# Two narrow attentions joined into one phase of sixteen blocks, with their loads fetched ahead and the router's order changed

## The diff under test

- The load phase is gone. X is loaded in 8 blocks, block 0 as the first transfer; the identity and the self attention's weights are loaded by transfers that ScalarE issues at the same time.
- Both attentions run in one phase: blocks 0 to 7 are the self attention, 8 to 15 the cross attention, with shared tiles and PSUM banks. Block 8 follows block 7 in the pipeline. The cross attention's weights, its first contexts, the plan's constants and the expert weights are queued behind X at the start.
- For block 0 the spreading of the keys over the heads is split between GpSimd and VectorE, and GpSimd clears VB before its first power. The bias row and query tables of the cross attention are made in block 6.
- The router's transposes stand ahead of the third unit's weighing of the values, and its last two blocks use the free score banks. The router's bias is added once in `plan_phase`.

```diff
-        run_phase(nc, load_phase, k)
-        run_phase(nc, narrow_attention_phase, k, cross=False)
         with ExitStack() as mixture:
             prepare_mixture(nc, k, mixture)
-            run_phase(nc, narrow_attention_phase, k, cross=True)
+            run_phase(nc, narrow_attention_phase, k)
...
+        def is_cross(nb):
+            return nb >= NB if isinstance(nb, int) else looped[0]
+        def run_loops(eng, prologue, step, epilogue):
+            prologue()
+            step(0, 0, prev=False, nxt=2)
+            looped[0] = False
+            with eng.Fori(0, NB // 2 - 2) as i:
+                for q in range(1, 3):
+                    step(i * 2 + q, q % 2, prev=True, nxt=2, rel=0)
+            for blk in range(NB - 3, NB + 2):
+                step(blk, blk % 2, prev=True, nxt=2)
+            looped[0] = True
+            with eng.Fori(1, NB // 2 - 1) as i:
+                for q in range(2):
+                    step(i * 2 + (NB + q), q, prev=True, nxt=2, rel=i * 2 + q)
+            for blk in range(ALL - 2, ALL):
+                step(blk, blk % 2, prev=True, nxt=ALL - 1 - blk)
+            epilogue()
...
         @block.sync
+            load_x(0)
+            for i, (_, staged, name) in enumerate(narrowed):
+                sp.dma_start(staged[:], d[name]).then_inc(staged_in[i // 2], 16)
+                if i == 1:
+                    for nb in range(1, 3):
+                        load_x(nb)
+            for nb in range(3, NB):
+                load_x(nb)
+            w = "L0_xattn_"
+            for dst, name in ((wk[1], "wkT"), (wq[1], "wqT"), (wo[1], "woT"), (bq, "bq"), (bk, "bk"), (bv, "bv"),
+                              (bo, "bo"), (temp, "temp"), (wv[1], "wvT")):
+                sp.dma_start(dst[:], d[w + name]).then_inc(weights[1], 16)
+            sp.dma_start(rw[:], d["L0_ffn_router_w"]).then_inc(weights[1], 16)
+            load_ctx(NB)
+            load_ctx(NB + 1)
+            for dst, name in k.plan_constants:
+                sp.dma_start(dst[:], d[name]).then_inc(k.plan_in, 16)
+            for dst, name in ((k.gate_w, "gate_w"), (k.up_w, "up_w"), (k.down_w, "down_w")):
+                sp.dma_start(dst[:], d[f"L0_ffn_{name}"]).then_inc(k.w_loaded, 16)
...
         @block.gpsimd
             def prologue():
                 nc.gpsimd.memset(minus_half[:], -0.5).then_inc(half_set, 1)
-                pool.wait_ge(half_set, 1)
-                power(0)
                 nc.gpsimd.memset(VB[:], 0.0).then_inc(v_zeroed, 1)
...
+                pool.wait_ge(half_set, 1)
+                power(0)
...
         @block.tensor, in step
+                    if u == 2 and routed:
+                        pe.wait_ge(x_done, blk)
+                        turn_x2(rel - 2, p, G_ps)
...
                     weigh_values(blk, u, p)
-                    if cross and u == 2 and later(blk, 2):
-                        turn_x2(blk - 2, p)
...
         @block.tensor, in epilogue
+                turn_x2(NB - 2, 0, S_ps[0][:, 0, :])
+                pe.wait_ge(l_ready, NB - 2)
+                turn_o(ALL - 1, 1)
+                logits(NB - 2, S_ps[0][:, 1, :])
+                project_o(ALL - 1)
+                turn_x2(NB - 1, 1, S_ps[1][:, 0, :])
+                logits(NB - 1, S_ps[1][:, 1, :])
...
         @block.scalar, in prologue
+                act.dma_start(k.ident[:], d["c_ident"]).then_inc(ident_in, 16)
+                for dst, name in ((wk[0], w + "wkT"), (wq[0], w + "wqT"), (of_head, "c_of_head"), (wv[0], w + "wvT"),
+                                  (wo[0], w + "woT")):
+                    act.dma_start(dst[:], d[name]).then_inc(weights[0], 16)
...
         @block.vector
+            def spread_half(nb):
+                dve.wait_ge(kT_ready, 1)
+                dve.wait_ge(weights[0], 16 * N_WEIGHTS[0])
+                src = KT[:].rearrange("c (b t) -> c b t", t=T)
+                for h in range(HALF // 2, HALF):
+                    last = nc.vector.tensor_scalar(KX[:, 0, :, h * T:(h + 1) * T], src, of_head[:, h:h + 1], None, ALU.mult)
+                last.then_inc(kx_halved, 1)
...
 plan_phase, VectorE
-            dve.wait_ge(loaded, 96)
+            dve.wait_ge(k.plan_in, 16 * len(k.plan_constants))
+            chained(tt(LG[:], LG[:], k.router_b[:].unsqueeze(1).broadcast_to([P, NU, NE]), ALU.add))
```

More of the change, by code:

```diff
@@ L109, in run_blocks_third, with narrow_attention_phase @@
     epilogue()
[L112 to L138, removed]
+def narrow_attention_phase(nc, k):
     UB = 4
     NB = NU // UB
+    ALL = 2 * NB
     BB = 2 * UB
@@ L152, in sb @@
         def sb(name, shape, dt=F32):
-            return ctx.enter_context(nc.sbuf_tensor(f"{n}_{name}", shape, dt))
+            return ctx.enter_context(nc.sbuf_tensor(f"n_{name}", shape, dt))
         def ps(name, shape):
-            return ctx.enter_context(nc.psum_tensor(f"{n}_{name}_ps", shape, F32))
+            return ctx.enter_context(nc.psum_tensor(f"n_{name}_ps", shape, F32))
         def sem(name):
[L159 to L164, removed]
+            return nc.alloc_semaphore(f"n_{name}")
+        narrowed = [(dst, sb(f"staged_{name}", list(dst.shape)), name)
+                    for dst, name in ((k.causal_keys, "c_causal_keys"), (k.causal_queries, "c_causal_queries"),
+                                      (k.identb, "c_ident"), (k.of_batch, "c_of_batch"))]
+        wq = [sb(f"wq{i}", [P, C]) for i in range(2)]
+        wk = [sb(f"wk{i}", [P, C]) for i in range(2)]
+        wv = [sb(f"wv{i}", [P, 2, C // 2]) for i in range(2)]
+        wo = [sb(f"wo{i}", [P, C]) for i in range(2)]
         bq = sb("bq", [P, 1])
@@ L197, in narrow_attention_phase @@
         G_ps = ps("G", [P, 512])
[L199 to L221, removed]
+        rw = sb("rw", [P, NE])
+        stats2 = sb("stats2", [P, UB, 6])
+        mv2 = sb("mv2", [P, UB, 2])
+        var2_eps = sb("var2_eps", [P, UB])
+        rstd2 = sb("rstd2", [P, UB])
+        centre2 = sb("centre2", [P, UB])
+        xn2 = sb("xn2", [P, 2, UB, C])
+        x2T = sb("x2T", [P, TOK])
+        stats2_done = sem("stats2_done")
+        var2_ready = sem("var2_ready")
+        rstd2_ready = sem("rstd2_ready")
+        centre2_ready = sem("centre2_ready")
+        xn2_ready = sem("xn2_ready")
+        kept = [sem("kept0"), sem("kept1")]
+        x2T_ps = sem("x2T_ps")
+        x2T_ready = sem("x2T_ready")
+        l_ps = sem("l_ps")
+        l_ready = sem("l_ready")
+        staged_in = [sem("causal_in"), sem("later_in")]
+        causal_ready = sem("causal_ready")
+        ident_in = sem("ident_in")
+        x_in = [sem(f"x_in{b}") for b in range(NB)]
+        weights = [sem("weights0"), sem("weights1")]
+        one_row_in = sem("one_row_in")
         ctx_in = [sem("ctx_in0"), sem("ctx_in1")]
@@ L256, in narrow_attention_phase, with rows_of, run @@
         passed = sem("passed")
-        N_WEIGHTS = 10 if cross else 5
+        N_WEIGHTS = (5, 10)
         block = ctx.enter_context(nc.Block())
+        looped = [False]
+        def is_cross(nb):
+            return nb >= NB if isinstance(nb, int) else looped[0]
+        def rows_of(nb):
+            return nb % NB if isinstance(nb, int) else nb
+        def run(eng, prologue, step, epilogue):
+            prologue()
+            step(0, 0, prev=False, nxt=2)
+            looped[0] = False
+            with eng.Fori(0, NB // 2 - 2) as i:
+                step(i * 2 + 1, 1, prev=True, nxt=2)
+                step(i * 2 + 2, 0, prev=True, nxt=2)
+            for blk in range(NB - 3, ALL):
+                step(blk, blk % 2, prev=True, nxt=min(2, ALL - 1 - blk))
+            epilogue()
+        def run_loops(eng, prologue, step, epilogue):
+            prologue()
+            step(0, 0, prev=False, nxt=2)
+            looped[0] = False
+            with eng.Fori(0, NB // 2 - 2) as i:
+                for q in range(1, 3):
[8 more added lines that the diff above has]
+                step(blk, blk % 2, prev=True, nxt=ALL - 1 - blk)
+            epilogue()
         def later(number, least):
@@ L270, in _ @@
         def _(sp):
[L271 to L281, removed]
@@ L296, in step @@
[L296 to L300, removed]
-                    keep_rows(blk - 2)
[L303 to L310, removed]
+            x_blocks = d["x"].rearrange("(u r) t d -> (r t) u d", r=2)
@@ new lines, in load_x, with load_ctx @@
+            def load_x(nb):
+                sp.dma_start(k.X[:, nb * UB:(nb + 1) * UB, :], x_blocks[:, nb * UB:(nb + 1) * UB, :]).then_inc(x_in[nb], 16)
+            def load_ctx(nb):
+                sp.dma_start(ctxT[:, nb % 2, :], d["ctxT"][:, (nb - NB) * TOK:(nb - NB + 1) * TOK]).then_inc(ctx_in[nb % 2], 16)
+            def keep_rows(nb):
+                i = nb - NB
+                sp.wait_ge(xn2_ready, i + 1)
+                rows = k.xn_rows[i * TOK:(i + 1) * TOK, :].rearrange("(u t) c -> t u c", t=P)
+                sp.dma_start(rows, xn2[:, i % 2]).then_inc(kept[i % 2], 16)
@@ new lines, in _ @@
```

(123 more changed lines are left out.)

204 lines of the change are left out of this document (98 added, 106 removed).

## The program it belongs to

```python
x = x + _L0_attn_ref(_layernorm(x), W_qkv, W_proj)            # causal, 16 heads of 8
x = x + _L0_xattn_ref(_layernorm(x), ctx, ctx, Wq, bq, ...)   # 16 heads of 8, temperature
x = x + _L0_ffn_ref(_layernorm(x), router_w, router_b, ...)   # 8 experts, top 2
x = x + _L1_attn_ref(...)                                     # not touched
x = x + _L1_xattn_ref(...)                                    # not touched
x = x + _L1_ffn_ref(...)                                      # not touched
...
# in _L0_ffn_ref
logits = jnp.einsum('bth,eh->bte', x, router_w) + router_b
topv, topi = jax.lax.top_k(logits, 2)
```

## Where the time went without the edit

| what | value |
|---|---|
| time, median of 3 runs | 1235.03 us (1230.79 to 1235.48) |
| the profiled execution | 1229.36 us, its span 1227.6 us |
| TensorE (PE) busy | 1029.2 us, 84% of the span |
| VectorE (DVE) busy | 856.3 us, 70% |
| ScalarE (ACT) busy | 589.2 us, 48% |
| GpSimd (POOL) busy | 567.9 us, 46% |
| PE busy, granted clock, 0 to 10 us | 0.00 us, 1.00 |
| the same, 10 to 20 us | 0.83 us, 1.00 |
| the same, 170 to 180 us | 9.18 us, 1.00 |
| the same, 180 to 190 us | 3.45 us, 0.60 |
| the same, 190 to 200 us | 2.53 us, 0.50 |
| the same, 200 to 210 us | 7.58 us, 0.50 |
| the same, 360 to 370 us | 10.00 us, 0.83 |
| the same, 390 to 400 us | 4.71 us, 0.50 |

### One profiled run, no edit

One profiled execution on the slowest core, in us unless ns is written; L12 is line 12 of the kernel. 1 busy time (PEld: TensorE's weight loads), 2 busy tenths in 40 slices (PEclk: granted clock), 3 DMA queues, 4 the chain that ended last, 5 costly groups with the idle time before them and its releaser, 6 DMA issues. The chain is left out here.

```text
span 1227.6 us, 38912 instructions
## 1 busy us (share of the span) xinstructions
PE 1029.2 (84%) x14835; PEld 832.0 (68%) x14836; DVE 856.3 (70%) x2046; ACT 589.2 (48%) x980; POOL 567.9 (46%) x713
## 2 busy tenths in 40 slices
PE   2999994899996289999995699999999999967464
PEld 1566662566665289999994578888888888846113
DVE  2787763687862764444442699999999999768576
ACT  1566551666653016666662244444444444447445
POOL 3334213425330023333322588888888887623104
PEclk9999995998986559999998799999999999956555
DMA  3000006000000001111123000000000000041002
GB/s 92 2 2 1 1 2 240 19 19 18 26 10 27 9 11 49 48 47 48 47 45 107 10 14 12 11 11 11 11 13 11 11 11 2 2 104 53 0 1 69
DMA packets 33371, 37.59 MB, mean 31 GB/s; under 512 B 6344, under 2 KB 26507, under 8 KB 32908
## 3 DMA queue, kind: packets, MB, share of 16 engines
q1 hardware_dynamic: 28942, 27.64, 7.5%
q0 software_dynamic: 4352, 8.92, 2.9%
HBM read 27.63 MB, written 8.91 MB: 30 GB/s over the span
## 5 line engine op out<-in xcount | busy, mean ns | idle before, releaser
L1206 POOL DMA_INDIRECT e_x<-xn_rows,e_where x72 | 68.1, 946 | 182.0 <-DVE e_where L1187 115.0
L1176 DVE COPY e_y<-e_Y_ps 128x128 f32<-128x128 f32 x72 | 21.0, 292 | 110.8 <-PE e_Y_ps L1143 110.8
L1363 POOL TENSOR_TENSOR a_E<-a_E,a_rsum 128x512 f32<-128x512 f32 x64 | 66.6, 1041 | 53.1 <-DVE a_rsum L1727 53.1
L331 POOL TENSOR_SCALAR a_KX<-a_KT,a_of_head 128x512 f32<-128x512 f32 x64 | 42.9, 691 | 86.6 <-ACT a_KT L569 86.6
L1095 ACT ACTIVATE e_gate_here<-m_gate_w 128x512 f32 x72 | 45.4, 630 | 68.1 <-PEq L85 43.9
L1133 PE MATMUL e_G_ps<-e_xT,e_gate_here 128*128 128x128 f32 x576 | 77.8, 279 | 0.0
L1133 PE MATMUL e_U_ps<-e_xT,e_up_here 128*128 128x128 f32 x576 | 77.0, 277 | 0.0
L1143 PE MATMUL e_Y_ps<-m_down_w,e_hT 128*128 x576 | 76.0, 275 | 0.2 <-DVE e_hT L1194 0.2
L1611 ACT ACTIVATE a_OT<-a_VQ_ps 128x512 f32<-128x512 f32 x64 | 38.2, 598 | 75.5 <-PE a_VQ_ps L1507 75.5
L1133 PEld LDWEIGHTS e_G_ps<-e_xT,e_gate_here 128*128 128x128 f32 x576 | 71.7, 196 | 0.0
L1133 PEld LDWEIGHTS e_U_ps<-e_xT,e_up_here 128*128 128x128 f32 x576 | 71.1, 194 | 0.0
(11 more groups left out here) (310 smaller groups left out, 2866.5 us busy)
## 6 DMA issues: line engine op xcount, KB each, us to landing
slot_out<-e_y SPq DMA_DIRECT2D x72, 64.0 KB, 1.6
x_ctxT<-in_ctxT SPq DMA_DIRECT2D x8, 256.0 KB, 3.2
m_gate_w<-in_L_ffn_gate_w SPq DMA_DIRECT2D x1, 2048.0 KB
m_up_w<-in_L_ffn_up_w SPq DMA_DIRECT2D x1, 2048.0 KB
m_down_w<-in_L_ffn_down_w SPq DMA_DIRECT2D x1, 2048.0 KB
xn_rows<-x_xn SPq DMA_DIRECT2D x8, 256.0 KB, 2.3
t_ctxT<-in_ctxT SPq DMA_DIRECT2D x8, 256.0 KB, 3.6
t_ctxK<-in_ctxK SPq DMA_DIRECT2D x8, 256.0 KB, 4.8
```

The costliest lines, as they stand in the source:

```text
L1206: nc.gpsimd.indirect_dma_start(out=x[:, j, :], out_offset=None, in_=k.xn_rows, in_offset=bass.IndirectOffsetOnAxis(ap=where[:, j, :], axis ...
L1363: nc.gpsimd.tensor_tensor(e, e, rsum[:, g % 2, :].unsqueeze(2).broadcast_to([P, GH * UB, T]), ALU.mult)\
```

## Forecast, written ahead of the run

Bound by a pipeline keeping TensorE near full use and three gaps where it is empty; 12.5 (start) + 32 (handover) + 3 + 3.5 (end, plan) + 1 (router) = 52 us gave 1183 us, range 1172 to 1195 us.

## On the chip

Change in run time: -5.0%.

The changed kernel takes 1172.21 us (median of 4 runs, 1169.77 to 1173.23) against 1233.7 us for the kernel before (4 runs, 1230.79 to 1235.48). The ratio is 0.9501, with a 95% interval of 0.9474 to 0.9527: it is faster by 61.5 us.

A forecast was written before the change was run, and what follows sets the result against it.

The forecast's parts named there:

- Start: Start of the kernel: statistics about 9.5 us earlier, split key spreading and moved VB clearing and table load perhaps 3 us: 12 to 13 us.
- Handover: Between the two attentions: without a refill, cross attention's unit 2 starts 33 us earlier; tables take back about 1 us: 32 us.
- End and plan: Cross attention's end: last normalisation no longer waits, 3 us; plan's start: no constants wait, less an added bias operation, 3.5 us.
- The router's order: Router's transposes ahead of the weighing, six blocks: up to 1 us a block saved or lost; counted as 1 us.
- The strongest way to a slower kernel: Joined loop with shared buffers: TensorE waits over 3.5 us more in each of 16 blocks; at 4 us, 1247 us; slower 0.02.

## Afterwards

### Why the prediction was right, and where it missed

**The main cause.** The time fell by 61.5 us because the pipeline no longer stands empty, above all at the handover between the two attentions: from the self attention's last scores to the third unit of the cross attention it was 46.77 us and is 13.47 us. With everything in the change but the joining of the phases the kernel took 1191.14 us and that stretch 38.08 us; the join takes 24.6 us out of it and pays 5.8 us back in the blocks on both sides, so it is worth 18.9 us, together with the new order of the last two blocks' router work, which that kernel leaves out too (21.7 us, if each kernel's gain is taken against the kernel before as timed with it). The rest is there without the join, by the traces of before and of that kernel: the earlier start (14.6 us), the router's work in the cross attention (15.2 us), the end and the plan (5.9 us), and 8.7 us of the handover, of which the loads fetched ahead give 4.6 us by themselves, and most of the other 4.1 us is a higher clock of TensorE on both sides of the hole. The predicted 1183 us, from a sum of 52 us, lies 11 us above the measured time. That 1172.21 us still falls into the range of 1172 to 1195 us is in part luck: it lies 0.2 us inside the lower end, because the router's term was 12.5 us too low while the handover's was 3 us too high and 7 us (by the profiles) were lost behind the plan's first choice, where the code is the same.

**Start, predicted as 12 to 13 us: right, 1 us too low.** The statistics start at 4.29 us and not at 13.63 us, when block 0 of X has landed; the third unit's scores come 13.80 us earlier. So 9.3 us are the earlier load, and 4.5 us a shorter chain from the statistics to these scores (22.2 us and not 26.7 us). One part of it is that GpSimd clears VB before the chain: the normalisation took 2.59 us beside that clearing and takes 1.11 us without it. In the kernel before:

```profile
16.35 2.02 POOL L346 MEMSET a_VB<- 128x2304 f32 x1
16.44 2.59 DVE L706 TENSOR_SCALAR a_xn<-X,a_mv,a_rstd 128x128 f32<-128x128 f32 x4 [1.21 <-POOL a_rstd L316]
```

The Trainium skill says in "SBUF — State Buffer", section "SBUF: two separate sides", that the pair of ports that GpSimd shares with VectorE, in some of VectorE's modes, is an exclusive lock. The trace agrees in so far as the four operations take 1.48 us longer beside a clearing of 2.02 us; it does not show the mode.

**Handover, predicted as 32 us: right in mechanism, 3 us too high.** The hole itself lost 33.3 us. But the pace of 4.53 us a unit was taken from a self attention whose last two blocks had nothing ahead of them to prepare. In the joined phase they prepare the cross attention's first two blocks: units 2 to 31 take 135.56 us and not 131.45 us, so 4.1 us of the refill did not vanish but moved into those blocks. The net is 29.2 us.

**End and plan, predicted as 3 + 3.5 us: right in sum, 6.7 us, the first part not for the reason given.** From the last unit's scores to the last copied logits it is 26.5 us and not 29.7 us, and from there to the plan's first choice 1.6 us and not 5.2 us: 3.2 and 3.5 us. The plan's wait for its constants is gone, and so is the last normalisation's wait for the block before it. But with everything in the change but the join and the new order of the last two blocks, the first stretch was 27.5 us already, so that order gives about 1 us: it takes out a wait of 2.5 us, and the last block's sum into X then comes 17.4 us behind the last scores and not 15.6 us. About 1 us more is the bias product (put back alone, the way from the last scores to the first choice took 1.0 us longer); what gave the rest was not separated.

**The router's order, predicted as 1 us: the step that failed.** The forecast saw that the transposes ahead of the weighing could save up to 1 us a block, or cost as much, and counted 1 us in all. Measured, the cross attention's units 2 to 31 fell by 13.5 us, and the traces split this:

- The waits, 6.0 us. With the old order put back alone, the changed kernel took 6.7 us more, and a routed block 20.55 us and not 19.26 us: in each block TensorE stood up to 1.08 us until ScalarE had copied the transposes, behind an exponential. Units 2 to 31 took 143.2 us and not 135.8 us, of which 1.4 us are one stretch at a lower clock.
- The product for the router's bias, 1.7 us. Put back alone it cost 0.34 us a block.
- The clock, 7.0 us. In the kernel before it fell to half for a while in three routed blocks. Two of them take 23.69 us where their neighbours take 20.9 us, and the third fall cost 1.4 us.
- The first block, a loss of 1.2 us: behind a refill it took 17.90 us, in the joined loop 19.06 us.

The forecast set the waits near nothing, since it let a gain and a loss of the same size cancel, and it had no term for the bias product's time and for the clock. With the new order alone, the kernel before took 12.9 us less, and its clock did not fall in the routed blocks.

**The strongest way to a slower kernel, a joined loop that waits in every block,** did not come true: routed blocks take 19.28 us or less, and blocks without router work 19.05 us, as before.

### What to carry to other kernels

A phase boundary costs what it takes to drain a pipeline and to fill it with one block's chain, link by link: price it by the distance between the last regular instruction on one side and the first regular one on the other, and subtract the look-ahead work that moves into the last blocks when the phases are joined. Where two engines hand a small result to and fro inside a busy loop, look at what stands in front of it in the other engine's queue: moving one step ahead, with its copy ahead of an exponential, was worth 7 us in one kernel here and 13 us in another, of which 6 us are the waits and most of the rest is the clock. When matmuls in one stretch take 1.6 us and in another 1.1 us for the same shape, read the granted clock before adding up gains.

### What the runs showed of the hardware

The granted clock fell to its lower level (1.2 GHz of 2.4) in the middle of a busy loop. In the kernel before, stretches of 4 us around one such fall:

```profile
286.00:290.00 4.00, 4.00 (x57) 2.71 (x55) 3.54 (x7) 2.83 (x6) 0.00 (x0) 1.00 0.30 83
290.00:294.00 4.00, 2.92 (x25) 2.00 (x25) 3.45 (x5) 1.74 (x3) 0.00 (x0) 1.00 0.17 54
294.00:298.00 4.00, 4.00 (x43) 2.98 (x41) 1.06 (x6) 2.46 (x3) 0.00 (x0) 0.59 0.00 0
298.00:302.00 4.00, 4.00 (x12) 0.95 (x11) 1.97 (x8) 0.69 (x1) 3.04 (x5) 0.56 0.00 0
```

Ahead of it TensorE had stood 1.08 us, in the wait for the router's copy. The kernel with only its loads fetched ahead repeats the blocks of before to 0.02 us, falls included (23.69 us in the two longest in both). Yet the changed kernel with the old order put back has the same wait of 1.08 us in four blocks and no fall there, and one fall in its last block, behind a wait of 0.51 us; and the one with the bias product put back has falls in two blocks without any router work. Over all traces, the routed blocks have falls in each of the three kernels with the old order (three, three and one), and in none of the four with the new order. What sets off a fall stays open; no run here isolated it.

The low clock also stayed on while the profile counts TensorE as busy throughout. The plan's products in the changed kernel run so, at half clock; VectorE, which makes their operands, is as busy, so short waits inside the count are not excluded:

```profile
360.00:380.00 20.00, 20.00 (x96) 20.00 (x95) 20.00 (x95) 0.00 (x0) 0.00 (x0) 0.50 0.00 0
```
